# Attention output in eight matmuls a unit with a sum on VectorE, two PSUM banks for the down product, and the low part of v on GpSimd

## The diff under test

The high and low part of v stand side by side, so that one matmul of 66 columns multiplies the high part of the weights with both; a second of 33 columns adds the low part of the weights to the first half. VectorE sums the two halves into another place of the same PSUM bank before it takes the reciprocal and scales. The down product of every second tile goes to bk_pt, and its wait for yout_ready looks one tile further back. The low part of v is subtracted on GpSimd, and ScalarE scales ct in place for it.

```diff
-        vpart = [[carve16(136)[:, 0:NK * KD].rearrange("p (g d) -> p g d", d=KD) for _ in range(2)]
-                 for _ in range(2)]
+        vboth = [carve16(NK * 68).rearrange("p (g d) -> p g d", d=68) for _ in range(2)]
+        vpart = [(both[:, :, 0:KD], both[:, :, KD:2 * KD]) for both in vboth]
...
-        o_ps = bk_qo[:, 352:352 + NR * 36].rearrange("p (h d) -> p h d", d=36)
+        o_ps = bk_qo[:, 0:NR * 68].rearrange("p (h d) -> p h d", d=68)
+        osum = bk_qo[:, 288:288 + NR * 34].rearrange("p (h d) -> p h d", d=34)[:, :, 0:KD]
+        accs = (bk_acc, bk_pt)
...
# TensorE
-                    vh, vl = vpart[((kc - 4) // 4) % 2]
+                    both = vboth[((kc - 4) // 4) % 2]
                     for n in range(NR):
-                        last = three(o_ps[:, n, 0:KD], tile[:, n, :], tile[:, NR + n, :],
-                                     vh[:, u, :], vl[:, u, :], True, True)
+                        pe.matmul(o_ps[:, n, 0:2 * KD], tile[:, n, :], both[:, u, 0:2 * KD],
+                                  start=n == 0, stop=False, skip_group_check=True)
+                        last = pe.matmul(o_ps[:, n, 0:KD], tile[:, NR + n, :], both[:, u, 0:KD],
+                                         start=False, stop=n == NR - 1, skip_group_check=True)
                     last.then_inc(o_ready, 1)
...
+                    acc = accs[((c - 2) // 4) % 2]
                     if j == 0:
-                        ge(pe, yout_ready, b + c - 2)
+                        ge(pe, yout_ready, b + c - 2 - 4)
...
-                        last = three(bk_acc[:], tile[:, n, :], tile[:, KT + n, :], down_t[:, 0, KT * j + n, :],
+                        last = three(acc[:], tile[:, n, :], tile[:, KT + n, :], down_t[:, 0, KT * j + n, :],
...
# ScalarE
+                    nc.scalar.activation(ct[par], ct[par], ACT.Identity, scale=FV).then_inc(vs_ready, 4)
+                    ge(act, vs_ready, b + kc + 4)
                     nc.scalar.activation(vpart[par][0][:, :, 0:HD], ct[par].rearrange("p (g d) -> p g d", d=HD),
-                                         ACT.Identity, scale=FV).then_inc(vhi_ready, 4)
+                                         ACT.Copy).then_inc(vhi_ready, 4)
...
# GpSimd, behind the low part of k and ahead of the operations of tile_live(13)
+                if tile_live(1):
+                    par = ((kc - 1) // 4) % 2
+                    ge(pool, vhi_ready, b + kc - 1 + 4)
+                    nc.gpsimd.tensor_tensor(vpart[par][1][:, :, 0:HD], ct[par].rearrange("p (g d) -> p g d", d=HD),
+                                            vpart[par][0][:, :, 0:HD], ALU.subtract).then_inc(v_ready, 4)
...
# VectorE
-                    v.scalar_tensor_tensor(yout[m], bk_acc[:], FO, x1f[m], ALU.mult, ALU.add
+                    v.scalar_tensor_tensor(yout[m], accs[m][:], FO, x1f[m], ALU.mult, ALU.add
...
-                if tile_live(1):
-                    par = ((kc - 1) // 4) % 2
-                    ge(v, vhi_ready, b + kc - 1 + 4)
-                    v.scalar_tensor_tensor(vpart[par][1][:, :, 0:HD], ct[par].rearrange("p (g d) -> p g d", d=HD), FV,
-                                           vpart[par][0][:, :, 0:HD], ALU.mult, ALU.subtract).then_inc(v_ready, 4)
...
                 if unit(4):
+                    u = (kc - 4) % 4
                     ge(v, o_ready, b + kc - 3)
                     ge(v, ao_ready, b + kc - 4)
-                    v.reciprocal(rsum.unsqueeze(2), o_ps[:, :, HD:KD]).then_inc(rsum_ready, 1)
-
-                if unit(4):
-                    u = (kc - 4) % 4
-                    ge(v, rsum_ready, b + kc - 3)
+                    v.tensor_reduce(osum, o_ps[:, :, 0:2 * KD].rearrange("p h (w d) -> p h d w", w=2), AX, ALU.add
+                                    ).then_inc(osum_ready, 1)
+                    ge(v, osum_ready, b + kc - 3)
+                    v.reciprocal(rsum.unsqueeze(2), osum[:, :, HD:KD]).then_inc(rsum_ready, 1)
                     if u == 0:
                         ge(v, aol_ready, b + kc - 4 - 4)
+                        v.sem_inc(v_waited, 1)
+                    ge(v, rsum_ready, b + kc - 3)
                     v.tensor_tensor(ao[((kc - 4) // 4) % 2][:, u * P:(u + 1) * P].rearrange("p (h d) -> p h d", d=HD),
-                                    o_ps[:, :, 0:HD], rsum.unsqueeze(2).broadcast_to([P, NR, HD]), ALU.mult
+                                    osum[:, :, 0:HD], rsum.unsqueeze(2).broadcast_to([P, NR, HD]), ALU.mult
                                     ).then_inc(ao_ready, 1)
```

More of the change, by code:

```diff
@@ L264, in bass_xattn_ffn @@
         o_ready = sem("o_ready")
+        osum_ready = sem("osum_ready")
         rsum_ready = sem("rsum_ready")
+        vs_ready = sem("vs_ready")
         ao_ready = sem("ao_ready")
```

## What the kernel has to compute

```python
def attention(q, k, v):                      # q = layernorm(x), k = v = ctx
    q, k = rope(heads(rms_norm(q))), rope(heads(rms_norm(k)))   # 16 heads of q, 4 of k and v, 32 wide
    scores = q @ k.T / sqrt(32)              # four heads of q share a head of k and v
    attn = softmax(where(causal, scores, -1e30))
    return (attn @ v) @ w_out.T
def ffn(x):                                  # inner size 2048
    h = silu(mx(x) @ mx(gate_w).T) * (mx(x) @ mx(up_w).T)
    return mx(h) @ mx(down_w).T              # mx: round to fp8 with one scale for 32 elements
x = x + attention(layernorm(x), ctx, ctx)
x = x + ffn(layernorm(x))
```

## Baseline

| What | Value |
|---|---|
| profiled execution, its span | 1387.01 us, 1385.1 us |
| busy over the span: PE, DVE, ACT, POOL | 89%, 80%, 55%, 75% |
| 500 to 700 us: PE, DVE, ACT, POOL busy | 198.41, 172.18, 119.68, 160.11 us of 200 |
| granted TensorE clock from 250 to 1300 us | 1.00 |
| one step without bk_row: gate product's start to the next | 704.97 to 713.26 us |
| one unit's attention output: first of twelve matmuls to the first of the scores | 710.14 to 710.45 us |
| VectorE's low part of v (L982) in that tile | 700.29 us, 1.17 us long |
| down product with bk_row before it: last scores matmul begins, bk_acc's first begins | 718.74 (four matmuls as one row), 719.43 us |

### Profiler output for the unedited kernel

One profiled execution on the slowest core, in us unless ns is written; L12 is line 12 of the kernel. 1 busy time (PEld: TensorE's weight loads), 2 busy tenths in 40 slices (PEclk: granted clock), 3 DMA queues, 4 the chain that ended last, 5 costly groups with the idle time before them and its releaser, 6 DMA issues.

```text
span 1385.1 us, 26127 instructions
## 1 busy us (share of the span) xinstructions
PE 1233.0 (89%) x7302; PEld 604.8 (44%) x7302; DVE 1112.8 (80%) x2190; ACT 760.6 (55%) x1593; POOL 1037.8 (75%) x966
## 2 busy tenths in 40 slices
PE   0345557999999999999999999999999999999997
PEld 0123333444444444444444444444444444444442
DVE  7988774888888888888888888888888888776553
ACT  1458875565566555555555555555556555553321
POOL 3659995887877877778887788877788888765552
PEclk9995667999999999999999999999999999999998
DMA  9726753666555665555655655655666666663322
GB/s 316 294 54 164 155 120 65 128 128 129 125 129 120 134 130 127 127 121 125 133 127 126 131 131 130 131 126 127 134 134 129 132 128 119 128 121 74 61 54 53
DMA packets 467286, 177.40 MB, mean 128 GB/s; under 512 B 431904, under 2 KB 436384, under 8 KB 466208
## 3 DMA queue, kind: packets, MB, share of 16 engines
q1 hardware_dynamic: 467232, 176.77, 57.8%
HBM read 55.05 MB, written 16.78 MB: 52 GB/s over the span
## 4 chain that ended last, share of the span: by engine, by line
POOL 31%; issue 20%; DVE 18%; PE 15%; ACT 9%; DMA 4%; SPq 2%; POOLq 1%; DVEq 1%; ACTq 0%
POOL area L821 8%; POOL area L836 5%; DVE area L977 3%; POOL area L847 3%; DVE area L975 3%; DMA area<-area 2%; POOL area L869 2%; POOL area L867 2%; POOL area L852 2%; POOL area L871 2%; DVE area L961 1%; DVE area L941 1%; DVE area L1066 1%; POOL area L826 1%; DVE area L969 1%
## 5 line engine op out<-in xcount | busy, mean ns | idle before, releaser
L686 ACT ACTIVATE bk_ht<-area 128x512 f32<-128x512 f32 x128 | 77.0, 602 | 293.1 <-POOL area L836 293.1
L821 POOL TENSOR_TENSOR area<-area 128x512 f32<-128x512 f32 x128 | 135.5, 1059 | 125.7 <-DVE area L977 125.6
L826 POOL TENSOR_TENSOR area<-area 128x512 f16<-128x512 f32 x128 | 148.1, 1157 | 99.6 <-ACT area L715 99.6
L626 PE MATMUL bk_acc<-down_t,area 128*128 128x512 f16 x512 | 195.3, 381 | 13.2 <-DVE area L969 6.9
L626 PE MATMUL bk_gate<-gate_t,area 128*128 128x512 f16 x512 | 195.0, 381 | 1.0 <-ACT down_t L785 0.7
L628 PE MATMUL bk_acc<-down_t,area 128*128 128x512 f16 x512 | 195.1, 381 | 0.0
L627 PE MATMUL bk_acc<-down_t,area 128*128 128x512 f16 x512 | 195.1, 381 | 0.0
L627 PE MATMUL bk_gate<-gate_t,area 128*128 128x512 f16 x512 | 194.8, 380 | 0.0
L628 PE MATMUL bk_gate<-gate_t,area 128*128 128x512 f16 x512 | 194.8, 380 | 0.0
L626 PE MATMUL bk_up<-up_t,area 128*128 128x512 f16 x512 | 194.0, 379 | 0.0
L627 PE MATMUL bk_up<-up_t,area 128*128 128x512 f16 x512 | 194.0, 379 | 0.0
(11 more groups left out here) (180 smaller groups left out, 2767.5 us busy)
## 6 DMA issues: line engine op xcount, KB each, us to landing
area<-in_x_dram SPq DMA_DIRECT2D x64, 256.0 KB, 3.0
area<-area SPq DMA_TRANSPOSE x576, 3.1
x_scratch<-area SPq DMA_DIRECT2D x32, 256.0 KB, 2.2
area<-x_scratch SPq DMA_DIRECT2D x32, 256.0 KB, 3.1
out_dram<-area SPq DMA_DIRECT2D x32, 256.0 KB, 2.2
gate_t<-in_L_ffn_gate_w_dram SPq DMA_DIRECT2D x4, 1024.0 KB, 10.2
up_t<-in_L_ffn_up_w_dram SPq DMA_DIRECT2D x1, 4096.0 KB, 17.4
down_t<-in_L_ffn_down_w_dram SPq DMA_DIRECT2D x1, 4096.0 KB, 18.9
```

The lines of the kernel that those rows point to most:

```text
L626: pe.matmul(dst, lhs_hi, rhs_hi, start=start, stop=False)
L821: nc.gpsimd.tensor_tensor(blocks(hd), blocks(yq[(c - 1) % 2]), spread(hm[(c - 1) % 2], NB), ALU.mult).then_inc(hd_ready, 1)
L826: nc.gpsimd.tensor_tensor(hdp[:, 1, :], hd, hdp[:, 0, :], ALU.subtract).then_inc(hlo_ready, 1)
```

## Measured

The kernel now needs 4.4% more time.

The changed kernel takes 1446.61 us (median of 6 runs, 1443.81 to 1447.69) against 1385.93 us for the kernel before in the same comparison: ratio 1.0438, 95% interval 1.0424 to 1.0451. It is 60.7 us slower. The profiled execution has a span of 1445.9 us, against 1385.1 us.

A forecast was written before the change was run, and what follows sets the result against it. The prediction took a loop of VectorE, GpSimd, ScalarE and the DMA queue, 36.2 us a tile, as the bound. 1386 + 52 us (26 tiles) = 1438 us, with setup's 2 us and the tail's 2 us offsetting; range 1398 to 1460.

The forecast's parts named there:

- TensorE does not set the pace: Steady stretch, 300 to 1200 us: no engine waits for TensorE, so its saved 0.27 us a tile and 0.09 us a unit bring nothing.
- VectorE's sum falls into its idle time: VectorE's added sum, an estimated 0.35 us a unit, falls mostly into idle time, and the low part of v leaves VectorE.
- The delay in the queue: SyncE's load waits for v_ready, the softmax transpose slips from 706.21 to about 710.8, and the loop grows about 2.0 us a tile.
- Setup: The part before the steady stretch: may add 2 us.
- The steady part: About 26 tiles issue such a load in the steady stretch, each about 2.0 us longer: 52 us.
- The tail: The end, where TensorE alone is busy: gives about 2 us back.
- That the delay is absorbed and TensorE's stream is the bound: Rival: 0.8 us a tile comes off 28 tiles, 22 us, giving 1364 us; chance of any faster result 0.08.
- That only GpSimd's 0.42 us is paid: Alternative: the loop pays only GpSimd's 0.42 us for the low part of v, giving 1398 us; no chance of its own.

## Afterwards

### Why the prediction was right, and which terms were too small

**The main cause.** The low part of v went to GpSimd, where it is computed late in GpSimd's step instead of early in VectorE's. SyncE's queue waits for it before it issues the next tile's loads, and the transposes of the hidden part and of the softmax stand behind these loads. They go out late, ScalarE waits once a tile, up to 5.1 us, for the softmax transpose whose source buffer it is about to overwrite, and GpSimd and VectorE wait behind ScalarE. Moving the low part of v alone makes the kernel 1445.95 us, as slow as the whole change (1446.61 us, against 1385.93 us before). With the whole change but the loads issued behind the transposes it is 1397.27 us, so the queue's order is worth 49.3 us. About 10 us are left; they are of the size of GpSimd's own 0.43 us a tile, but no run parts these from ScalarE's added scaling or the later loads.

**TensorE does not set the pace.** The prediction said so, because in the waits of the steady stretch no engine waited for TensorE, though TensorE was busy 198.41 of 200 us. Two banks alone took away its one wait and left the time at 1387.1 us beside 1387.02 us. With the low part of v back on VectorE, eight matmuls and two banks together gave 1388.14 us. The Trainium skill ("Perfetto Trace Analysis", Identifying the Most-Contended Engine) advises to optimize the engine with the highest occupancy first, and warns that the share of time in which the matmul unit is busy is not a good measure of how close a kernel is to roofline. The warning leaves the other engines, of which VectorE is the fullest (172.18 of 200 us, GpSimd 160.11). This case does not bear the advice out: four sums of 0.43 us a tile added to VectorE, with the eight matmuls, left the tile period at 36.23 us, while one operation of 0.43 us moved to GpSimd left it 0.39 us longer even with the loads behind the transposes.

**VectorE's sum falls into its idle time.** The prediction put it at 0.35 us a unit and it took 0.43 us; with it and the low part both on VectorE, the tile period was 36.23 us beside 36.21 us. That run has the eight matmuls and the two banks too, so a small cost of the sum that they pay back is not excluded; the eight matmuls without the sum were not tried. VectorE's wait for ScalarE shrank from 23.1 to 12.2 us in 400 us.

**The delay in the queue.** The prediction followed one chain: low part of v behind GpSimd's multiplication, then load, then the two transposes, then ScalarE. Counted from the end of that multiplication, it put the softmax transpose at 3.8 us and ScalarE's copy of the hidden part's high part (L715 before, L722 after) at 7.8 us; the trace has 3.78 and 7.98 us, where it was 5.77 us before. Most of the difference to the forecast is the transpose itself: from its issue to ScalarE's start it takes 3.66 us there instead of 3.39 us. A tile became 2.13 us longer on average over the 26 tiles, and 2.15 us in most, where 2.0 us was forecast.

**The terms that were too small.** Setup was put at 2 us, without a row for it, and cost 6.7 us: the 24 steps that setup already runs, without the feed-forward part, hold the same chain, and ScalarE waits there 4.03, 1.97 and 2.19 us for the softmax transpose. With the loads behind the transposes the start of the steady part is 3.1 us late, with the low part of v back on VectorE 1.0 us. The steady part was put at 52 us, 26 tiles of 2.0 us, and its 26 tiles lost 55.5 us. The tail was to give 2 us back; the changed kernel fell another 1.2 us behind and then won back 2.1 us, 0.9 us net. Together these misses, 4.7, 3.5 and 1.1 us, make up the difference between 1438 and 1446.61 us to within 1 us.

**The rivals named.** That the delay is absorbed and TensorE's stream is the bound (1364 us) fell: nothing was gained even where the queue was free. Its 0.8 us a tile does not follow from the savings that were listed, 0.27 us a tile and 0.09 us for each of four units, which add up to 0.63 us. That only GpSimd's 0.42 us is paid (1398 us) comes close to the kernel with the loads behind the transposes, which took 1397.27 us, and not to the change as it stands.

### What to carry to other kernels

An engine that was busy 99% of the time was not the bottleneck here, and the sign was that no engine waited for it: look in the waits for the engines that wait for one another, and follow the loop that they form, before paying for savings elsewhere. When an operation moves to another engine, ask at which point of that engine's step it will run, and which in-order queue waits for its semaphore: what is delayed is everything that stands behind that wait, not only what needs the result. Where such a queue holds both early loads and urgent transposes, putting the load behind the transposes can win back most of such a loss (49.3 of 60.7 us here), though here leaving the low part where it was won back all of it.

### What the runs showed of the hardware

A short wait cost TensorE more than its length in some tiles and not in others. In the changed kernel TensorE waited for the late transpose of the hidden part and then ran at the lower of its two levels, 1.2 GHz. The windows view (window, its length, then busy time of PE, PEld, DVE, ACT, POOL, then the granted clock, DMA share and GB/s) over such a wait, and in the last line over another wait:

```profile
740.00:746.00 6.00, 3.28 (x26) 1.61 (x23) 5.23 (x12) 2.30 (x6) 5.48 (x6) 0.98 0.66 168
746.00:749.00 3.00, 2.82 (x7) 1.01 (x8) 0.88 (x3) 1.67 (x4) 0.47 (x2) 0.50 0.52 112
749.00:755.00 6.00, 6.00 (x29) 2.68 (x28) 5.54 (x13) 3.14 (x8) 5.30 (x6) 0.99 0.66 142
...
976.00:979.00 3.00, 2.60 (x12) 1.18 (x13) 1.01 (x4) 1.55 (x3) 0.48 (x2) 1.00 0.54 110
```

and TensorE's own timeline at both:

```profile
746.18 0.61 PE L633 MATMUL bk_acc<-down_t,area 128*128 128x512 f16 x1 [2.90 <-DMA area<-area]
746.58 0.63 PE L634 MATMUL bk_acc<-down_t,area 128*128 128x512 f16 x1
747.01 0.63 PE L635 MATMUL bk_acc<-down_t,area 128*128 128x512 f16 x1
...
749.35 0.38 PE L635 MATMUL bk_acc<-down_t,area 128*128 128x512 f16 x1
749.57 0.38 PE L633 MATMUL bk_acc<-down_t,area 128*128 128x512 f16 x1
...
976.40 0.39 PE L633 MATMUL bk_acc<-down_t,area 128*128 128x512 f16 x1 [2.93 <-DMA area<-area]
976.63 0.38 PE L634 MATMUL bk_acc<-down_t,area 128*128 128x512 f16 x1
```

The matmuls follow each other 0.43 us apart at granted clock 0.50, and 0.22 us apart once it is back near 1. The wait of 2.93 us that ends at 976.40 us was followed by matmuls 0.23 us apart at granted clock 1.00, so the length of the wait alone does not decide. The kernel before holds 1.00 from 250 to 1300 us.

From 250 to 1200 us the changed kernel has ten stretches of lower clock, and 30 to 41 us after the start of nine of them VectorE's read of bk_up (L1011) waits 1.24 us for TensorE; after three waits of 2.83 to 2.93 us that kept the clock (ending at 515.08, 976.40 and 1129.66 us) neither this read nor ScalarE's tanh waits for it in the next tile. In most tiles this costs nothing that can be seen: the tile that starts at 744.97 us, with the stretch above, took 38.32 us, and the one that starts at 975.11 us, without one, 38.28 us. Behind the longest (granted clock 0.72 and 0.60 from 665 to 675 us) ScalarE's tanh and VectorE's read of bk_up waited 1.59 and 1.24 us near 705 us, and the tile from 705.30 us took 39.67 us instead of 38.35 us. Tiles longer than 39 us are few (4 of the 26 in the steady part), so this is a small share of the loss.

Small matmuls here were hardly cheaper with fewer columns. Twelve matmuls of 33 columns spread over 0.31 us, 26 ns each; the eight that replace them, half of them 66 columns wide, over 0.23 us (742.67 to 742.90 us), 29 ns each. The Trainium skill ("TensorE: Matmul & The Clock Gate", Wait — 56ns, not 53.3ns?) says that the distance between starts never falls below about 25 ns, however few the columns. The trace agrees with it as far as it goes: with 33 columns the starts are 26 ns apart, and the time saved came from there being four matmuls fewer.
